# The first product of batches 4 to 15 in three float32r passes instead of seven float32 half products

### Which function is being tuned?

```python
# x (16, 256, 512), cond (16, 256), W3 (256, 512), W2 (512, 512), weight, rram (512, 512)
q_emb = relu(cond @ W3 + b3)
v_sum = sum(x, axis=1, keepdims=True)
h = relu(((256 * x + v_sum) * q_emb[:, None, :]) @ W2 + b2)          # first product
x_q = where(h > 0.33, 0.5, where(h < -0.33, -0.5, 0.0))
w_q = where(weight > 0.2, 0.6, where(weight < -0.2, -0.6, 0.0))
out = x + einsum('bsd,od->bso', x_q, w_q + rram)                     # second product
```

### What does the change do?

For batches 4 to 15, in blocks of two batches (512 tokens), the first product is the sum of three float32r passes. Each operand v is cut to an upper part hi (a bit mask, on VectorE, and a cast on ScalarE), a rest v - hi (GpSimd, in place), the raised rest lo = 4096 * rest (VectorE for x), and a difference df = hi - lo (GpSimd). The passes are hi*hi, lo*lo, and df*df; between the second and the third ScalarE multiplies the bank by -(4096 + 1) in place, and the comparison is `is_lt` against a threshold turned and scaled in the same way. The parts of W2 are made once, near the start. The second product is whole for all batches, eight matmuls of 512 columns for each tile of 128 tokens. The weight's quantization, sum and lower part go from GpSimd to VectorE and come earlier in VectorE's program; x_res has three blocks of four tiles in place of eight tiles.

```diff
+            def cut(n):                       # VectorE, after scaling
+                nc.vector.tensor_scalar(x_cut[:, n % 2].bitcast(I32), xT[:, s, :, cols].bitcast(I32), UPPER, None,
+                                        ALU.bitwise_and).then_inc(s_cut, 1)
+            def upper(n):                     # ScalarE
+                nc.scalar.copy(x_hi[:, s, :, cols], x_cut[:, n % 2]).then_inc(s_x_hi, 1)
+            def rest(n):                      # GpSimd
+                nc.gpsimd.tensor_tensor(xT[:, s, :, cols], xT[:, s, :, cols], x_cut[:, n % 2],
+                                        ALU.subtract).then_inc(s_x_rest, 1)
+            def lower(n):                     # VectorE
+                nc.vector.tensor_scalar(x_lo[:, s, :, cols], xT[:, s, :, cols], A, None, ALU.mult).then_inc(s_x_lo, 1)
+            def differ(n):                    # GpSimd
+                nc.gpsimd.tensor_tensor(x_df[:, s, :, cols], x_cut[:, n % 2], x_lo[:, s, :, cols].bitcast(F32),
+                                        ALU.subtract).then_inc(s_x_df, 1)
+            def turn(b, m):                   # ScalarE
+                nc.scalar.activation(hid_ps[m][:], hid_ps[m][:], ACT.Copy, scale=-(A + 1.0)).then_inc(s_turned, 1)
...
 VectorE's program
             prepare_second()
+            for k in range(KD):
+                cut_w2(k)
             prepare(2)
             prepare(3)
+            compare_weight()
+            sum_weight(0)
+            transpose_weight(0)
+            sum_weight(1)
+            transpose_weight(1)
+            for m in range(KD):
+                direct_hidden(0, m)
+            lower_weight(0)
+            lower_weight(1)
             transpose_batch(4)
             transpose_batch(5)
+            for m in range(KD):
+                direct_hidden(1, m)
+            cut(4)
+            finish(0, 0)
+            finish(0, 1)
+            cut(5)
+            lower(4)
+            finish(0, 2)
+            finish(0, 3)
+            transpose_batch(6)
+            lower(5)
+            transpose_batch(7)
+            for b in range(DIRECT, BLOCKS):
+                first, ahead = 2 * b + 2, 2 * b + 4
+                if first < B:
+                    cut(first)
+                    cut(first + 1)
+                if ahead < B:
+                    transpose_batch(ahead)
+                finish(b - 1, 0)
+                finish(b - 1, 1)
+                hidden(b, 0)
+                hidden(b, 1)
+                if first < B:
+                    lower(first)
+                    lower(first + 1)
+                if ahead < B:
+                    transpose_batch(ahead + 1)
+                finish(b - 1, 2)
+                finish(b - 1, 3)
+                hidden(b, 2)
+                hidden(b, 3)
...
 ScalarE's program
+            accumulate(4)
+            scale(4)
+            upper(4)
+            accumulate(5)
+            scale(5)
+            upper(5)
+            accumulate(6)
+            scale(6)
+            accumulate(7)
+            scale(7)
+            for b in range(DIRECT, BLOCKS):
+                first, ahead = 2 * b + 2, 2 * b + 4
+                turn(b, 0)
+                if first < B:
+                    upper(first)
+                turn(b, 1)
+                if first < B:
+                    upper(first + 1)
+                if ahead < B:
+                    accumulate(ahead)
+                    scale(ahead)
+                turn(b, 2)
+                turn(b, 3)
+                if ahead < B:
+                    accumulate(ahead + 1)
+                    scale(ahead + 1)
...
 TensorE's program
+            def two_passes(b, m):
+                pe.wait_ge(s_x_hi, 2 * (b - DIRECT + 1))
+                for k in range(KD):
+                    nc.tensor.matmul(hid_ps[m][:], w2_hi[:, k, m], x_hi[:, b % 2, k], start=(k == 0), stop=False)
+                pe.wait_ge(s_x_lo, 2 * (b - DIRECT + 1))
+                for k in range(KD):
+                    mm = nc.tensor.matmul(hid_ps[m][:], w2_lo[:, k, m], x_lo[:, b % 2, k], start=False, stop=(k == KD - 1))
+            def third_pass(b, m):
+                pe.wait_ge(s_x_df, 2 * (b - DIRECT + 1))
+                pe.wait_ge(s_turned, KD * (b - DIRECT) + m + 1)
+                for k in range(KD):
+                    mm = nc.tensor.matmul(hid_ps[m][:], w2_df[:, k, m], x_df[:, b % 2, k],
+                                          start=False, stop=(k == KD - 1), skip_group_check=True)
...
+            for c in range(TILES):
+                project(0, c, out_ps[c], every)
+            for b in range(DIRECT, BLOCKS):
+                two_passes(b, 0)
+                two_passes(b, 1)
+                project(b - 1, 0, out_ps[0], every)
+                project(b - 1, 1, out_ps[1], every)
+                third_pass(b, 0)
+                third_pass(b, 1)
+                two_passes(b, 2)
+                two_passes(b, 3)
+                project(b - 1, 2, out_ps[2], every)
+                project(b - 1, 3, out_ps[3], every)
+                third_pass(b, 2)
+                third_pass(b, 3)
```

More of the change, by code:

```diff
@@ L57, in adaln_ffn_kernel @@
     TOK = 2 * N
-    PAIRS = B // 2
+    BLOCKS = B // 2
+    TILES = TOK // P
+    DIRECT = 2
+    FIRST = 2 * DIRECT
     SLOTS = 2
+    RES = 3
     WARM = 8
@@ L75, in adaln_ffn_kernel @@
     rram_split = rram.rearrange("(n t) (q f) -> q t n f", t=BLK, q=QUADS)
[L78 to L82, removed]
     CHUNK_SUMS = (0, 1)
-    VECTOR_SUMS = (2, 3, 6, 7)
-    XS_DONE = tuple((n + 1) * KD for n in range(B))
+    VECTOR_SUMS = (2, 3)
     SCALAR_SUMS = tuple(n for n in range(B) if n not in CHUNK_SUMS + VECTOR_SUMS)
@@ L102, in adaln_ffn_kernel @@
         x_in = sbuf("x_in", [P, SLOTS, 2 * NB, FQ])
[L103 to L106, removed]
+        x_res = sbuf("x_res", [P, RES * TILES, D])
+        xT = sbuf("xT", [P, 2, KD, TOK])
+        x_cut = sbuf("x_cut", [P, 2, KD, N])
+        x_hi = sbuf("x_hi", [P, 2, KD, TOK], F32R)
+        x_lo = sbuf("x_lo", [P, 2, KD, TOK], F32R)
+        x_df = sbuf("x_df", [P, 2, KD, TOK], F32R)
+        hid = sbuf("hid", [P, 2, KD, TOK], F32R)
         w2_sb = sbuf("w2_sb", [P, KD, D])
-        s_mix = sbuf("s_mix", [P, 4, 2, 2, P])
+        w2_hi = sbuf("w2_hi", [P, KD, KD, P], F32R)
+        w2_lo = sbuf("w2_lo", [P, KD, KD, P], F32R)
+        w2_df = sbuf("w2_df", [P, KD, KD, P], F32R)
         wT = sbuf("wT", [P, KD, D])
@@ L179, in adaln_ffn_kernel @@
         s_th = sem("threshold_ready")
-        s_mix_done = sem("weight_sum_ready")
-        s_tsum = sem("token_sum_ready")
-        s_cls = sem("direct_product_ready")
[L183 to L191, removed]
+        s_w2_cut = sem("w2_cut_to_twelve_bits")
+        s_w2_hi = sem("w2_upper_part_ready")
+        s_w2_raised = sem("w2_lower_part_raised")
+        s_w2_lo = sem("w2_lower_part_ready")
+        s_w2_df = sem("w2_difference_ready")
+        s_cut = sem("x_cut_to_twelve_bits")
+        s_x_hi = sem("x_upper_part_ready")
+        s_x_rest = sem("x_rest_ready")
+        s_x_lo = sem("x_lower_part_ready")
+        s_x_df = sem("x_difference_ready")
+        s_cls = sem("direct_product_ready")
+        s_two = sem("two_passes_ready")
+        s_turned = sem("two_passes_scaled")
+        s_three = sem("three_passes_ready")
+        s_hid = sem("hidden_chunk_ready")
         s_out_ps = sem("out_product_ready")
         s_out = sem("out_tile_ready")
[L194 to L209, removed]
+        s_lt = sem("weight_below_compared")
+        s_sign = sem("weight_sign_ready")
         s_wsum = sem("weight_summed")
@@ L231, in load_pair, with load_res, store @@
                     sp.dma_start(x_in[q * BLK:(q + 1) * BLK, p % SLOTS], x_split[p, q]).then_inc(s_x_in[p], DMA)
[L233 to L247, removed]
+            def load_res(b):
+                first = res_tile(b, 0)
+                sp.dma_start(x_res[:, first:first + TILES], x_tiles[:, b * TILES:(b + 1) * TILES]
+                             ).then_inc(s_x_res[b], DMA)
+            def store(b, c):
+                sp.wait_ge(s_out, TILES * b + c + 1)
+                sp.dma_start(out_tiles[b * TILES + c], x_res[:, res_tile(b, c)]).then_inc(s_stored[b], DMA)
             sp.dma_start(cond_in[:], cond_rows).then_inc(s_cond, DMA)
@@ L263, in _ @@
                                  x_split[1, q, :, b * NB:(b + 1) * NB]).then_inc(s_x_second[b], DMA)
+            for q in range(QUADS):
+                sp.dma_start(w_in[q * BLK:(q + 1) * BLK], weight_split[q]).then_inc(s_w, DMA)
+            for q in range(QUADS):
+                sp.dma_start(r_in[q * BLK:(q + 1) * BLK], rram_split[q]).then_inc(s_r, DMA)
             sp.wait_ge(s_tr, 1)
             load_pair(2)
-            for q in range(QUADS):
-                sp.dma_start(w_in[q * BLK:(q + 1) * BLK], weight_split[q]).then_inc(s_w, DMA)
+            load_res(0)
             sp.wait_ge(s_tr, 3)
             load_pair(3)
-            for q in range(QUADS):
```

(167 more changed lines are left out.)

564 lines of the change are left out of this document (87 added, 477 removed).

### Where does the old version spend its time?

How to read it: one execution, slowest core, us unless ns; L and a number is a source line. 1 busy time by engine, 2 the same in 40 slices (tenths; PEclk the granted TensorE clock), 3 DMA queues, 4 the chain that set the end, 5 groups by cost and what they waited for, 6 DMA issues and landing times.

```text
span 171.1 us, 2177 instructions
## 1 busy us (share of the span) xinstructions
PE 165.2 (97%) x684; PEld 122.3 (71%) x684; DVE 131.6 (77%) x196; ACT 67.7 (40%) x173; POOL 85.4 (50%) x85
## 2 busy tenths in 40 slices
PE   7989999999899999999999999999999999999991
PEld 2889997777445478687645459997644459999991
DVE  3589997998999997785978878779926167776751
ACT  2154269927202269998109994531000001001000
POOL 3000950659105691560199002758498003999990
PEclk9999999999999999999999999999999999999999
DMA  5999999999700594609949204993293000353166
GB/s 168 223 238 247 234 217 225 219 222 211 137 0 0 129 356 126 124 9 226 377 173 337 107 0 119 329 347 131 82 325 145 0 4 3 121 199 113 66 255 231
DMA packets 31211, 28.99 MB, mean 169 GB/s; under 512 B 1600, under 2 KB 22368, under 8 KB 31200
## 3 DMA queue, kind: packets, MB, share of 16 engines
q1 hardware_dynamic: 30128, 28.07, 60.4%
q10 hardware_dynamic: 1008, 0.79, 1.6%
q0 software_dynamic: 64, 0.00, 0.0%
HBM read 20.47 MB, written 8.39 MB: 169 GB/s over the span
## 4 chain that ended last, share of the span: by engine, by line
PE 92%; issue 1%; DVE 1%; ACT 0%; ACTq 0%
PE out_ps L955 12%; PE hid_ps L955 10%; PE out_ps L932 9%; PE out_ps L1018 8%; PE hid_ps L925 6%; PE hid_ps L883 6%; PE hid_ps L859 6%; PE hid_ps L898 6%; PE hid_ps L906 6%; PE hid_ps L918 6%; PE hid_ps L866 6%; PE hid_ps L1005 5%; PE hid_ps L1010 4%; PE hid_ps L932 2%; ACT xT L430 0%
## 5 line engine op out<-in xcount | busy, mean ns | idle before, releaser
L430 ACT ACTIVATE xT<-xT,coef,q_scale 128x256 f32<-128x256 f32 x64 | 33.9, 592 | 14.0 <-DVE coef L583 7.8
L532 DVE STREAM_TRANSPOSE xT<-x_in 128x1024 f32<-128x1024 f32 x15 | 30.8, 2060 | 0.1
L436 ACT ACTIVATE junk<-xT,q_emb 128x256 bf16<-128x256 f32 x40 | 19.8, 496 | 11.6 <-DVE xT L532 11.4
L370 POOL TENSOR_TENSOR x_res<-x_res,pieces 128x256 f32<-128x256 f32 x8 | 5.9, 734 | 27.3 <-DVE x_res L706 27.3
L486 ACT ACTIVATE pieces<-out_ps 128x256 f32<-128x256 f32 x6 | 2.3, 387 | 32.5 <-PE out_ps L955 29.6
L1018 PE MATMUL out_ps<-xT,w_sb 128*128 128x512 f32 x32 | 14.1, 600 | 0.0
L376 POOL TENSOR_TENSOR x_res<-x_res,pieces 128x256 f32<-128x256 f32 x16 | 13.5, 863 | 0.0
L932 PE MATMUL out_ps<-wT_lo,hid 128*128 128x512 f32 x32 | 13.3, 415 | 0.0
L932 PE MATMUL out_ps<-wT_hi,hid 128*128 128x512 f32 x32 | 12.5, 390 | 0.0
L1018 PEld LDWEIGHTS out_ps<-xT,w_sb 128*128 128x128 f32 x32 | 9.8, 309 | 3.7
L883 PE MATMUL hid_ps<-t_sum,s_mix 128*128 128x512 f32 x24 | 11.4, 595 | 0.7 <-issue 0.7
(11 more groups left out here) (134 smaller groups left out, 415.8 us busy)
## 6 DMA issues: line engine op xcount, KB each, us to landing
x_in<-in_x SPq DMA_DIRECT2D x24, 256.0 KB, 5.4
x_res<-in_x SPq DMA_DIRECT2D x3, 2048.0 KB, 9.2
out<-x_res SPq DMA_DIRECT2D x24, 256.0 KB, 3.6
x_in<-in_x SPq DMA_DIRECT2D x1, 2048.0 KB, 9.8
out<-x_in SPq DMA_DIRECT2D x7, 256.0 KB, 2.1
x_in<-in_x SPq DMA_DIRECT2D x12, 128.0 KB, 6.5
w_sb<-in_L_cond_W SPq DMA_DIRECT2D x4, 256.0 KB, 6.4
x_res<-in_L_ffn_weight SPq DMA_DIRECT2D x4, 256.0 KB, 7.1
```

The lines of the kernel that those rows point to most:

```text
L430: nc.scalar.activation(part, part, ACT.Identity, bias=coef[:, n, k:k + 1], scale=q_scale[:, n, k:k + 1]).then_inc(s_xs, 1)
L532: nc.vector.transpose(xT[:, s, :, cols].rearrange("p j (n t) -> p n j t", t=BLK), x_in[:, p % SLOTS, b * NB:(b + 1) * NB].rearrange("p n ( ...
```

### What were the times without the change?

| | before |
|---|---|
| median of the runs | 173.03 us (172.81 to 173.16) |
| the profiled execution's own span | 171.1 us |
| TensorE busy | 165.2 us (97%), 684 matmul records |
| VectorE, ScalarE, GpSimd busy | 131.6, 67.7, 85.4 us |
| chain that ended last | TensorE 92% |
| granted TensorE clock | full throughout |
| VectorE tensor_scalar 128x2048, in SBUF | 1.23 us |
| VectorE tensor_tensor 128x1024, in SBUF | 1.21 us and up |
| VectorE on a 128x512 bank of PSUM | 0.68 to 0.74 us |
| GpSimd tensor_tensor 128x1024 | 2.35 us |
| ScalarE cast 128x1024; scaled copy of a bank | 1.05 us; 0.60 us |
| end of the last matmul to the end of the span | 3.4 us |

### What happened to the run time?

The edit cost 6.9% of the run time.

The changed kernel takes 185.12 us (184.85 to 186.16) against 173.09 us for the kernel before in the same runs: a ratio of 1.069, 95% interval 1.065 to 1.073. It is 12.0 us slower. The profiled executions have spans of 183.3 and 171.1 us, so the traces have to account for 12.2 us.

What follows compares the result with a forecast made beforehand. TensorE was taken to bound the kernel: 58 us of start, 116 us for 512 matmuls, 3.4 us of tail and a 3 us stall give a span near 181 us; timed runs are 1.9 us above span. Likeliest 182 us, range 177 to 187.

Steps and rivals of the forecast that it cites:

- TensorE bounds the kernel: Whole kernel: TensorE is busy for 165.2 of 171.1 us, so the forecast counts its matmuls.
- The net gain of the matmuls: All TensorE matmuls, removed against added: TensorE sheds some 5 to 6 us, with the switches between types.
- The term of the removed products: First product: 84 float32 products of halves go, 74 us; 288 float32r passes, 65.5 us, come in.
- VectorE's queue reaches the banks of batches 2 and 3 too late: Start: added VectorE work delays freeing these banks to about 45 us, while TensorE stands 5 us.
- batch 5's x_lo: Start, after the projections: raised behind a transpose of 2 us, it comes at about 59 us; TensorE loses another 5 us.
- ScalarE's scaling of batches 6 and 7 delays the first turn: Start, first passes: ScalarE scales these batches before its first turn of a bank, some 3 us more.
- The first wait: Start, ahead of batches 2 and 3: their float32 work ends at about 40 us, against 38.9 before.
- The forecast end: From 58 us on: 512 matmuls of 0.227 us, 116 us, then tail and stall, a span near 181 us.
- The stall of the turns and the tail: First turn and kernel end: a 3 us stall and 3.4 us of tail after the matmuls.

### Why was the prediction right, and where it was not?

The change makes the kernel 12 us slower, and the cause is its start. TensorE waits 13.8 us in the first 72 us and at the last block, against 0.7 us before, and runs 13 matmuls at half clock, another 2.7 us; the new matmuls give back 3 us. With VectorE's weight work, ScalarE's sums of batches 4 to 7 and GpSimd's parts of W2 left out of the start, and all else as it was but for the order of a few loads, the kernel took 173.94 us, a ratio to the kernel before of 1.000 (0.996 to 1.005), and from its first third pass to the end it took 112.9 us, as many as with one omission alone. Singly, the omissions gave 6.1, 2.4 and 2.5 us of the 12.

Point by point:

- That TensorE bounds the kernel and its matmuls can be counted was right for the later blocks: two batches cost 18.13 us, 80 matmuls of 0.227 us, without a gap, and of 18 us VectorE was busy for 12.0, ScalarE for 12.4 and GpSimd for 10.3.
- The net gain of the matmuls was put at 5 to 6 us. Measured, it is 3 us if TensorE's waits are counted from the modelled ends of its records, and some 4.5 us if they are counted from start to start. The term of the removed products was mis-sized: 84 float32 products were put at 74 us, and by the rows before (below), where two such products take 1.72 us, they are 72. With 65.4 us for the passes and 3 us more for the second product, the rows give 4.

```profile
48.19 1.88 PE L898 MATMUL hid_ps<-t_sum,s_mix 128*128 128x512 f32 x4
49.91 1.88 PE L906 MATMUL hid_ps<-t_sum,s_mix 128*128 128x512 f32 x4
```

- That VectorE's queue reaches the banks of batches 2 and 3 too late, so that TensorE stands 5 us, was right: it stood 5.8 us, from 41.9 to 47.7 us. The queue got there at 46.8 us, and 45 was forecast. With the weight work left out this wait vanished and the kernel took 179.0 us.
- That batch 5's x_lo (the raised rest) makes TensorE wait again was right, but the size was off: 5 us were forecast, 2.9 measured. x_lo came at 61.8 us, not 59, and the projections ahead of it lasted to 57.9 us, not 53, since they began 2.7 us late and lost another 2.7 us to the clock. The reason given, that its raising stands behind the transpose of batch 6, is not what set the time. With the three omissions and the raising put ahead of that transpose, x_lo was ready 2.9 us after GpSimd's rest of batch 5, as with the transpose in front. GpSimd goes straight on to the difference of batch 4, and in all seven traces the raising ended 0.54 to 0.56 us after that operation. The forecast had no term for this.
- That ScalarE's scaling of batches 6 and 7 delays the first turn was right in kind: 3 us were forecast, 1.5 measured. Without those sums and those of batches 4 and 5 the wait was gone. The sums of batches 6 and 7 were VectorE's before; the change gave them to ScalarE.
- The first wait, 2.7 us ahead of the float32 product of batches 2 and 3, was put at about 1 us: the product was to end at 40 us and ended at 41.9. GpSimd's operations on W2 had held VectorE's two small products for 1.3 and 0.7 us beyond their own time. With those GpSimd operations replaced by early fills this wait shrank to 1.0 us and the kernel took 182.6 us.
- The granted clock was not in the forecast at all. It fell to half after the wait of 5.8 us and took 2.7 us. Spare matmuls did not remove it: with 24 of them in that wait the projections ran at full clock, the clock fell after the next two waits (1.9 and 3.4 us) instead, and the kernel took 186.6 us.

The forecast end was a sum: 58 us at the start of the first passes, 116 us for 512 matmuls, 3 us of stall and 3.4 us after the last matmul, 181 us of span. Measured: those passes, counted back from x_lo at 61.8 us by their first four matmuls, start at 60.9; then 116.4 us of matmuls, 1.5 us of turns, 0.8 us at the last block (not forecast), and 2.7 us after the last matmul, 182.3 of 183.3 us. Most of the last microsecond is again the counting: from start to start the turns cost 2.0 us and the last block 1.1. So the forecast was 2 us short. x_lo was 3 us late, and the contention with GpSimd (3.3 us of VectorE's queue) and the half clock, which lie behind that, were both absent from the forecast. The stall of the turns and the tail were put some 2 us too long together, a wait at the last block was left out, and that the total came so near owes something to luck.

What stays open is whether the start can be served in time with all its work done. The omissions took work away, and more of it than the change had brought: VectorE compared the weight before the change too, and transposed it, only later, and ScalarE summed batches 4 and 5 then as now. No run put the same work in a better order and kept it whole, and none took back only what the change had moved.

### What carries over to other kernels?

A cheaper form of an operation on the busiest engine is paid for by helpers, and the place to look is not their share of the span (VectorE was 65% busy here, less than before) but the stage where they already have no gap. Follow each new operand through the helpers' queues, in program order, up to the first time it is needed. Look for waits of several microseconds on TensorE, since work at half clock can follow them (2.7 us here, behind a wait of 5.8). When VectorE and GpSimd use SBUF at the same time, look at which one starts first: putting an operation earlier in VectorE's program gains nothing if GpSimd has just begun a long one.

### What did the runs show of the hardware?

- The granted clock fell after waits of 2.6 us (without the sums, ahead of the float32 product of batches 2 and 3), 3.0 us (three omissions and the other order) and 3.4 us (in three kernels), and stayed full after others of 2.7, 2.8 and 2.9 us. With the three omissions TensorE waited 2.8 us in the profiled execution, and of ten executions those with a mean clock of 1.00 took 172.0 to 172.7 us, those with 0.99 took 173.6 to 174.3, and two with 0.98 took 175.8 and 176.4.
- Some VectorE operations that start during a GpSimd operation end only after it: a product of 128x4 ended within 0.1 us behind it (1.49 us instead of 0.17), a tensor_scalar of 128x1024 0.55 us behind it (2.82 us instead of 0.69). VectorE's transposes kept their 2.0 to 2.1 us beside GpSimd's work, and so did its reduction (1.22 us).
- Matmuls of 512 columns in float32r start 0.227 us apart at the full clock and 0.427 us apart at half.
